# Three half tiles in a list of expert tiles: 16 of 512 places and three of 256 instead of 19 of 512

## The reference, cut to the stage that changes

The program runs a layer of attention and matrix products, a second one with rotary self-attention, and last a mixture of experts. Only this last stage changes. Here D = 256, HIDDEN = 768, four experts, two of them for each of the 8 × 512 tokens; all in float32.

## Time and profile before

| | |
|---|---|
| median of three runs | 2631.96 us (2631.0 to 2632.53) |
| profiled execution | 2624.02 us, span 2622.4 us |
| busy: PE, DVE, ACT, POOL | 2294.9, 1876.8, 1498.4, 933.3 us |
| stretch 2120 to 2300 us (whole tiles) | PE busy 178.15 of 180, granted clock 1.00 |
| stretch 2090 to 2120 us (first tile) | PE busy 19.32 of 30, granted clock 0.70 |
| first gate or up matmul of the experts | at 2102.55 us |
| one scatter of 128 rows (POOL L2506), mean | 1092 ns |
| one gather of 128 rows (POOL L2491), mean | 1062 ns |

### The profile page before, as it was taken

One profiled execution on the slowest core, in us unless ns is written; L12 is line 12 of the kernel. 1 busy time (PEld: TensorE's weight loads), 2 busy tenths in 40 slices (PEclk: granted clock), 3 DMA queues, 4 the chain that ended last, 5 costly groups with the idle time before them and its releaser, 6 DMA issues. The chain is left out here.

```text
span 2622.4 us, 46014 instructions
## 1 busy us (share of the span) xinstructions
PE 2294.9 (88%) x15521; PEld 1556.4 (59%) x15589; DVE 1876.8 (72%) x3594; ACT 1498.4 (57%) x2725; POOL 933.3 (36%) x1035
## 2 busy tenths in 40 slices
PE   2899999999996785999999687899997599999997
PEld 1677777777775453333333243555554488888886
DVE  7877888787774885888888476677774556666664
ACT  3777677777773342777777321566664444545453
POOL 3555455555543113011111111223334235445453
PEclk8999999999998997899999788899998699999999
DMA  7444344444442785333332033322220434544442
GB/s 178 101 89 101 89 96 95 98 93 97 89 90 67 242 254 175 105 115 98 98 98 72 23 96 96 85 70 70 78 70 26 141 126 145 149 141 150 147 146 48
DMA packets 215448, 284.95 MB, mean 109 GB/s; under 512 B 49439, under 2 KB 127520, under 8 KB 215232
## 3 DMA queue, kind: packets, MB, share of 16 engines
q1 hardware_dynamic: 198816, 247.45, 33.8%
q0 software_dynamic: 15936, 34.14, 5.3%
q10 hardware_dynamic: 480, 0.59, 0.1%
HBM read 156.15 MB, written 64.55 MB: 84 GB/s over the span
## 5 line engine op out<-in xcount | busy, mean ns | idle before, releaser
L386 POOL TENSOR_SCALAR l_row_probs<-l_row_probs,l_sums_inv 128x384 f32<-128x384 f32 (+2 forms) x384 | 364.2, 963 | 389.6 <-DVE l_sums_inv L509 389.6
L1146 DVE TENSOR_REDUCE l_maxes<-l_ps 128x2 fp32r<-128x1024 f32 x256 | 311.3, 1222 | 70.2 <-PE l_ps L1024 60.4
L1199 ACT ACTIVATE l_probs<-l_ps 128x1024 f32<-128x1024 f32 x256 | 258.0, 1022 | 92.3 <-PE l_ps L1063 91.9
L604 ACT ACTIVATE l_row_probs<-l_ps,l_minus_max 128x512 f32<-128x512 f32 (+3 forms) x512 | 262.9, 537 | 12.5 <-DVE l_minus_max L492 12.4
L1146 DVE TENSOR_REDUCE sa_maxes<-sa_ps 128x2 fp32r<-128x1024 f32 (+3 forms) x256 | 204.0, 821 | 85.7 <-PE sa_ps L1032 85.6
L492 DVE TENSOR_REDUCE l_minus_max<-l_ps 128x1 f32<-128x512 f32 (+3 forms) x512 | 218.1, 485 | 47.1 <-PE l_ps L742 47.0
L1199 ACT ACTIVATE sa_probs<-sa_ps 128x1024 f32<-128x1024 f32 (+1 forms) x192 | 165.8, 878 | 83.0 <-PE sa_ps L1072 83.0
L738 PE MATMUL l_ps<-l_K,l_Q 128*128 128x256 f32 (+2 forms) x512 | 204.6, 400 | 0.2 <-ACT l_row_probs L604 0.2
L756 PE MATMUL l_ps<-ident,l_row_probs 128*128 128x128 f32 x1280 | 165.0, 276 | 7.4 <-POOL l_row_probs L386 3.9
L740 PE MATMUL l_ps<-l_K,l_Q_hi 128*128 128x256 f32 (+2 forms) x512 | 166.8, 326 | 0.0
L629 ACT ACTIVATE l_probs<-l_ps 128x1024 f32<-128x1024 f32 x128 | 132.5, 1035 | 57.2 <-PE l_ps L756 57.2
(11 more groups left out here) (370 smaller groups left out, 5736.1 us busy)
## 6 DMA issues: line engine op xcount, KB each, us to landing
ex_raw<-in_L_ffn_w_dram SPq DMA_DIRECT2D x171, 256.0 KB, 3.5
l_K<-l_K_hi SPq DMA_DIRECT2D x256, 128.0 KB, 2.3
l_Q<-l_Q_hi SPq DMA_DIRECT2D x128, 128.0 KB, 2.3
l_Q<-l_Q_lo SPq DMA_DIRECT2D x128, 128.0 KB, 2.3
l_QS<-l_q SPq DMA_DIRECT2D x192, 64.0 KB, 2.2
sa_QS<-sa_q SPq DMA_DIRECT2D x192, 64.0 KB, 2.3
l_KS<-l_k SPq DMA_DIRECT2D x186, 64.0 KB, 2.2
l_v<-kv_V SPq DMA_DIRECT2D x8, 1024.0 KB, 6.6
```

The costliest lines, as they stand in the source:

```text
L386: pool.tensor_scalar(part, part, sums_inv[:, n % 2, qt:qt + 1], None, ALU.mult).then_inc(scaled, 1)
L604: act.activation(row_probs[:, n % 2, to:to + w], ps[:, at:at + w], ACT.Exp, bias=minus_max[:, n % 2, qt:qt + 1], accum_out=sums[:, n % 2, ...
L1146: dve.tensor_reduce(self.maxes[:, n % 3, slot:slot + HALF + 1:HALF], ps[:, to:to + 2 * BANK].rearrange("p (e m) -> p e m", e=2)[:, :, off: ...
L1199: act.activation(self.probs[:, n % 4, :, to:to + w], ps[:, at:at + 2 * BANK].rearrange("p (e m) -> p e m", e=2)[:, :, 0:w], ACT.Exp, scale ...
```

```diff
-    SLOT_TILES = 2 * B * S // ROWS + 3
-    COLS = SLOT_TILES * RT
+    WHOLE = 2 * B * S // ROWS
+    SLOT_TILES = WHOLE + 3
+    COLS = WHOLE * RT + 3 * HALF // P
+    ORDER = [WHOLE, *range(WHOLE // 2), WHOLE + 1, *range(WHOLE // 2, WHOLE), WHOLE + 2]
+    def tiles_of(cls, j):
+        return cls.RT if cls.ORDER[j] < cls.WHOLE else cls.HALF // P
...
+            if i == 1:
+                pe.wait_ge(wg_ld, 32)
             if i:
                 gate(i - 1)
...
-        step(dve.tensor_reduce(self.tiles[:, 0, 2:], self.over[:, :, :], AX, ALU.add))
+        step(dve.tensor_reduce(self.halves[:, :], self.over[:, :, :], AX, ALU.add))
+        step(dve.tensor_reduce(self.tiles[:, 0, 0, 2:], self.over[:, :, 1::2], AX, ALU.add))
+        step(dve.tensor_scalar(self.turn[:, :], self.tile_no[:, self.WHOLE:], -1.0, float(self.WHOLE + 2), ALU.mult, ALU.add))
...
+        step(dve.tensor_tensor(self.odd[:, :, :], self.odd[:, :, :], self.shift[:, :].unsqueeze(1).to_broadcast([P, G, E]),
+                               ALU.mult))
+        step.wait()
+        step(dve.tensor_tensor(self.pos[:, :, :], self.pos[:, :, :], self.odd[:, :, :], ALU.add))
...
-                for t in range(RT):
+                for t in range(tiles_of(j)):
                     pool.indirect_dma_start(taken[:, j % 2, t, :], None, rows, offset(route.take, j, t)).then_inc(row_ld[j % 2], 16)
...
-            pe.wait_ge(small_ld, 32)
-            route.pe_logits(pe, XP, ident, wg)
+            route.pe_logits(pe, XP, ident, wg, small_ld)
...
-                                       x[:, j % 2, c * ROWS:(c + 1) * ROWS], start=(k == 0), stop=(k == len(passes) - 1))
+                                       x[:, j % 2, c * ROWS:c * ROWS + P * tiles_of(j)], start=(k == 0), stop=(k == len(passes) - 1))
...
-                act.activation(h_hi[:, m % 2, :], h[:, m % 2, :], ACT.Copy).then_inc(h_hi_ready, 1)
+                act.activation(h_hi[:, m % 2, 0:P * tiles_of(j)], h[:, m % 2, 0:P * tiles_of(j)], ACT.Copy).then_inc(h_hi_ready, 1)
...
-                dve.tensor_tensor(h[:, m % 2, :], gated[:, m % 2, :], ps[:, GB + 512 * (m % 2):GB + 512 * (m % 2) + ROWS],
+                w = P * tiles_of(j)
+                dve.tensor_tensor(h[:, m % 2, 0:w], gated[:, m % 2, 0:w], ps[:, GB + 512 * (m % 2):GB + 512 * (m % 2) + w],
                                   ALU.mult).then_inc(h_ready, 1)
```

More of the change, by code:

```diff
@@ L2128, with column_of, tiles_before, tiles_like @@
 class Routing:
-    ROWS = 512
+    ROWS, HALF = 512, 256
     RT = ROWS // P
-    SLOT_TILES = 2 * B * S // ROWS + 3
-    COLS = SLOT_TILES * RT
+    WHOLE = 2 * B * S // ROWS
+    SLOT_TILES = WHOLE + 3
+    COLS = WHOLE * RT + 3 * HALF // P
+    ORDER = [WHOLE, *range(WHOLE // 2), WHOLE + 1, *range(WHOLE // 2, WHOLE), WHOLE + 2]
+    @classmethod
+    def tiles_of(cls, j):
+        return cls.RT if cls.ORDER[j] < cls.WHOLE else cls.HALF // P
+    @classmethod
+    def column_of(cls, j):
+        k = cls.ORDER[j]
+        return cls.RT * k if k < cls.WHOLE else cls.RT * cls.WHOLE + (k - cls.WHOLE) * cls.HALF // P
+    @classmethod
+    def tiles_before(cls, j):
+        return sum(cls.tiles_of(i) for i in range(j))
+    @classmethod
+    def tiles_like(cls, j):
+        return sum(cls.tiles_of(i) for i in range(j % 2, j + 1, 2))
     def __init__(self, nc, stack, sem, ps, free):
@@ L2149, in __init__ @@
         self.run = sb("run", [P, 2, G // 2 + G, E])
-        self.MOST = B * S // self.ROWS
+        self.MOST = B * S // self.HALF
         self.at_tile, self.over = sb("at_tile", [P, self.MOST]), sb("over", [P, E, self.MOST])
-        self.tiles = sb("tiles", [P, 3, 2 + E])
+        self.tiles = sb("tiles", [P, 3, 2, 2 + E])
         self.tile_no, self.past = sb("tile_no", [P, self.SLOT_TILES]), sb("past", [P, self.SLOT_TILES, E - 1])
@@ L2155, in __init__ @@
         self.four, self.is_expert = sb("four", [P, E]), sb("is_expert", [P, self.SLOT_TILES, E])
-        self.pos, self.far = sb("pos", [P, G, E]), sb("far", [P, G, E])
+        self.halves, self.turn = sb("halves", [P, E]), sb("turn", [P, 3])
+        self.before_half, self.no_half = sb("before_half", [P, 3, E]), sb("no_half", [P, 3])
+        self.rows_whole, self.base = sb("rows_whole", [P, E]), sb("base", [P, E])
+        self.fourth, self.shift = sb("fourth", [P, E]), sb("shift", [P, E])
+        self.pos, self.far, self.odd = (sb(n, [P, G, E]) for n in ("pos", "far", "odd"))
         self.slot, self.slot_no = sb("slot", [P, G, 2]), sb("slot_no", [P, G, 2], I32)
@@ L2188, in pool_tables @@
         pool.memset(self.run[:, :, :, :], 0.0).then_inc(built, 1)
-        pool.memset(self.tiles[:, :, :], 0.0).then_inc(built, 1)
+        pool.memset(self.tiles[:, :, :, :], 0.0).then_inc(built, 1)
         pool.memset(self.better[:, :, :, :], 0.0).then_inc(built, 1)
@@ L2197, in pool_tables @@
         n = 8
-        for dst, count, step in ((self.lanes, P, 1), (self.columns, self.COLS, 1), (self.at_tile, self.MOST, self.ROWS),
+        for dst, count, step in ((self.lanes, P, 1), (self.columns, self.COLS, 1), (self.at_tile, self.MOST, self.HALF),
                                  (self.tile_no, self.SLOT_TILES, 1), (self.four, self.E, 1)):
@@ L2216, in dve_norm, with pe_logits @@
             norm.scale(dve, XP, g, self.scaled)
-    def pe_logits(self, pe, XP, ident, wg):
+    def pe_logits(self, pe, XP, ident, wg, wg_ld):
         def gate(i):
@@ L2323, in dve_slots @@
         step.wait()
-        step(dve.tensor_reduce(self.tiles[:, 0, 2:], self.over[:, :, :], AX, ALU.add))
+        step(dve.tensor_reduce(self.halves[:, :], self.over[:, :, :], AX, ALU.add))
+        step(dve.tensor_reduce(self.tiles[:, 0, 0, 2:], self.over[:, :, 1::2], AX, ALU.add))
+        step(dve.tensor_scalar(self.turn[:, :], self.tile_no[:, self.WHOLE:], -1.0, float(self.WHOLE + 2), ALU.mult, ALU.add))
         step.wait()
-        step(dve.tensor_tensor(self.tiles[:, 1, 2:], self.tiles[:, 0, 2:], self.tiles[:, 0, 1:1 + E], ALU.add))
+        step(dve.scalar_tensor_tensor(out=self.tiles[:, 0, 1, 2:], in0=self.tiles[:, 0, 0, 2:], scalar=-2.0,
+                                      in1=self.halves[:, :], op0=ALU.mult, op1=ALU.add))
@@ L2327, in dve_slots @@
+        step(dve.tensor_scalar(self.tile_no[:, :], self.tile_no[:, :], float(self.WHOLE), None, ALU.min))
         step.wait()
-        step(dve.tensor_tensor(self.tiles[:, 2, 2:], self.tiles[:, 1, 2:], self.tiles[:, 1, 0:E], ALU.add))
+        step(dve.tensor_tensor(self.tiles[:, 1, :, 2:], self.tiles[:, 0, :, 2:], self.tiles[:, 0, :, 1:1 + E], ALU.add))
         step.wait()
-        first = self.tiles[:, 2, 1:1 + E]
+        step(dve.tensor_tensor(self.tiles[:, 2, :, 2:], self.tiles[:, 1, :, 2:], self.tiles[:, 1, :, 0:E], ALU.add))
@@ L2331, in dve_slots @@
+        step.wait()
+        first, halves_before, halves_to = self.tiles[:, 2, 0, 1:1 + E], self.tiles[:, 2, 1, 1:1 + E], self.tiles[:, 2, 1, 2:2 + E]
+        ranks = self.ps[:, self.RANK:self.RANK + n].rearrange("p (g e) -> p g e", e=E)
         step(dve.tensor_tensor(self.past[:, :, :], self.tile_no[:, :].unsqueeze(2).to_broadcast([P, self.SLOT_TILES, E - 1]),
                                first[:, 1:E].unsqueeze(1).to_broadcast([P, self.SLOT_TILES, E - 1]), ALU.is_ge))
-        step(dve.scalar_tensor_tensor(out=self.pos[:, :, :], in0=first.unsqueeze(1).to_broadcast([P, G, E]),
-                                      scalar=float(self.ROWS), in1=self.run[:, src, pad - 1:pad - 1 + G, :],
-                                      op0=ALU.mult, op1=ALU.add))
+        step(dve.tensor_tensor(self.before_half[:, :, :], self.turn[:, :].unsqueeze(2).to_broadcast([P, 3, E]),
+                               halves_to.unsqueeze(1).to_broadcast([P, 3, E]), ALU.is_ge))
@@ L2336, in dve_slots @@
+        step(dve.tensor_scalar(self.rows_whole[:, :], self.tiles[:, 0, 0, 2:], float(self.ROWS), None, ALU.mult))
+        step(dve.tensor_scalar(self.base[:, :], first, float(self.ROWS), None, ALU.mult))
+        step(dve.tensor_scalar(self.fourth[:, :], halves_before, 3.0, None, ALU.is_ge))
+        step(dve.tensor_tensor(self.pos[:, :, :], self.run[:, src, pad - 1:pad - 1 + G, :], ranks, ALU.add))
         step.wait()
         step(dve.tensor_reduce(self.expert[:, :], self.past[:, :, :], AX, ALU.add))
-        ranks = self.ps[:, self.RANK:self.RANK + n].rearrange("p (g e) -> p g e", e=E)
@@ L2339, in dve_slots @@
-        step(dve.tensor_tensor(self.pos[:, :, :], self.pos[:, :, :], ranks, ALU.add))
+        step(dve.tensor_reduce(self.turn[:, :], self.before_half[:, :, :], AX, ALU.add))
+        step(dve.tensor_tensor(self.fourth[:, :], self.fourth[:, :], halves_before, ALU.add))
+        step(dve.tensor_tensor(self.shift[:, :], self.rows_whole[:, :], self.base[:, :], ALU.add))
+        step(dve.tensor_tensor(self.odd[:, :, :], self.pos[:, :, :], self.rows_whole[:, :].unsqueeze(1).to_broadcast([P, G, E]),
+                               ALU.is_ge))
@@ new lines, in dve_slots @@
+        step.wait()
```

(64 more changed lines are left out.)

## The result

The changed kernel takes 2594.07 us (median of four runs, 2589.22 to 2598.43) against 2631.48 us before: ratio 0.9857, 95% interval 0.9837 to 0.9877, or 37.4 us less. In its profiled execution (2598.43 us) the part ahead of the experts, which is the same program, took 11.1 us longer than in that of before, so stretches are compared here and not spans.

A forecast was written before the change was run, and what follows sets the result against it. TensorE was taken to set the pace in the experts, with the ring limiting half tiles that have splits. Three half tiles save 35 us, early transposes 2.3, routing steps cost 3: net about -34, so 2597 us, range 2588 to 2608.

The forecast's parts named there:

- TensorE's half piece: In a half tile, each of six hidden pieces takes TensorE about 2.1 us, half of a whole piece; 13 us a tile.
- The ring: In half tiles, product, rounding, split and subtraction take about 2.6 us a piece; tile 18 us with sums and copies, saving 8.
- The first tile: At the experts' start, the half tile saves 8 us, and 4 for two gathers fewer and half the transposes and copies.
- The last tile: No splits left: saves 13 us on TensorE and 3.5 at the end, less 1.5 waiting on its gathered sums.
- Routing: Ahead of the experts' tiles, transposes starting early gain 2.3 us; some fifteen more VectorE steps before the lists cost 3 us.
- The way to slower: Gaps in half tiles drop TensorE's clock, two whole tiles then run at half speed: +50 us, 2648 us; chance slower 0.02.

## Why the prediction was right, and where its terms were off

The main cause of the 37.4 us is the halved width of three tiles' compute. In the kernel before, computing three of its 19 tiles on half their columns, with all lists, gathers and scatters kept, gave 2598.1 us against 2630.5 (ratio 0.9874), and its stretch from the first gate matmul to the end of the last down matmul was 473.2 us, the same as the changed kernel's; before it was 508.7 us. The forecast of 2597 us rested on this, and 2594 us was measured.

- **TensorE's half piece.** Forecast: 2.1 us for a hidden piece of a half tile. Measured: 1.42 us of gate and up matmuls and 0.73 us of down matmuls, 2.15 us.
- **The ring.** Forecast: split (0.84 us), subtraction (0.96), product and rounding on ScalarE and VectorE turn in 2.6 us a piece and hold a half tile to 18 us, a gain of 8. The ring is there: with three half tiles side by side the products came 2.51 us apart (2.87 us with a copy between), and with the split cut to half its columns 2.15 us. In the changed kernel VectorE took 17.8 us from the first product of the middle half tile to the first of the next tile, so as the ring's own time the 18 us were right. But the half tile cost the kernel only 15.4 us and gained 11.2 us. The step that was off, and made the gain 3.2 us too small, is to charge the tile with all of the ring's time: the whole tile before it took VectorE 1.6 us less than a usual one (24.96 instead of 26.60 us) and the whole tile behind it 0.8 us less (25.79). A whole tile's piece (4.2 us on TensorE) is longer than the ring's turn, so the ring starts on the half tile early (its first product came 3.00 us after the one before, not 4.20) and catches up behind it (3.65 us between the first two products of the next tile, not 4.43). The likely reason why TensorE does not stand meanwhile is that it has two pieces' buffers to run ahead in; around the middle half tile only two waits above 0.3 us are left, of 0.76 and 0.73 us. The run-ahead itself was not tried by changing the buffers.
- **Why one engine's delay reaches the other.** The Trainium skill, "TensorE: Matmul & The Clock Gate", section "Architectural detail: the array is 16× 32×32, not 1× 128×128", says that the queues of ScalarE and VectorE are strictly first in, first out. The trace agrees: with the half tiles side by side ScalarE had finished a Silu at 2345.40 us (2345.03 + 0.37), but VectorE's product with it began at 2347.83, behind additions that had waited 1.32 us for gathered sums and behind a subtraction.
- **The first tile.** Forecast: 8 us for the half tile and 4 for fewer gathers and half the transposes and copies ahead of it. Measured: 12.1 us in the stretch of the first tiles and 3.9 of the 4.9 us ahead of it, 16.0 in all. The clock helped: TensorE worked at 1.2 GHz for 3.4 us after its first gate matmul (granted 0.50 from 2108 to 2112 us, 0.99 from 2112 to 2125), and for 5.4 us before the change. The same page of the Trainium skill, section "What's actually happening", says that the default is the throttled clock and that activity releases it; the trace agrees, with 10.9 us of idle time ahead of the first tile's transposes. Two microseconds less at half speed are worth about 1 us (an estimate); with the 11.2 us of a half tile between whole ones that makes 12.2.
- **The last tile.** Forecast: 13 us on TensorE, 3.5 at the end, less 1.5 for late sums, 15 in all. Measured: 12.3 + 2.6 = 14.9. The total fits by luck, as both gains were smaller and the wait for the sums did not come: the changed kernel gathers two blocks of sums for this tile. With four, in the kernel that had only the compute halved, they landed 3.3 us after the last down matmul.
- **Routing.** Forecast: 2.3 us gained by earlier transposes, 3 us lost to more VectorE steps. Measured: the scores were ready 2.8 us sooner after the start of the stage, and the VectorE steps from the scores to the marks took 12.74 us instead of 10.25, 2.5 more; the shorter lists, which the forecast left out, gave back 0.6.
- **What the sum lacked.** The mechanism was right in the main, but that the total came out so near is luck, because two misses cancel: the half tiles and the start gave some 9 us more than forecast, and 6.3 us were lost after the last scatter, where the span ended 11.2 us after the end of its issue instead of 4.9. That part goes with the smaller number of indirect DMAs and not with the half tiles: with 18 spare gathers added, which bring the number back to 228 from 210, it was 4.7 us and the one execution took 2586.0 us; with 18 memsets in their place 10.9 us and 2591.0 us. Why the number matters stayed open.
- **The way to slower.** The fear that gaps in half tiles drop TensorE's clock did not come true in the changed kernel: granted 1.00 from 2336 to 2354 us and from 2565 to 2582 us. It did where half tiles stood side by side with the splitting halved: 3.17 us of idle time, then 0.50 from 2342 to 2346 us. Even there it lasted 5.7 us, not the two whole tiles of the forecast.
- **Where the half tiles stand** matters. First, in the middle and last: 2594.1 us. After 4, 8 and 12 whole tiles: 2602.7 us, because the shorter start (about 4 us) and end (2.6 us) are lost and the stretch from the first gate matmul to the end of the last down matmul is 1.9 us longer. Side by side: 2607.6 us, with this stretch 4.9 us longer.

## What to carry to other kernels

When one dimension of a tile is halved, list what is not halved (here weight splits and the round trip of gathered sums) and ask whether it turns slower than the halved engine. The long tiles around a short one can take up part of that time (here 2.4 of 17.8 us); where several short ones stand in a row they can't. Put the short tiles where their latency is exposed, at the start and the end. Compare a kernel's end as well as its middle: a stretch behind the last useful instruction can eat a seventh of the gain (here 6.3 of some 43 us).

## What was not expected of the hardware

- From the end of the last scatter's issue to the end of the span: 4.9 us in both kernels with the old lists and 228 indirect DMAs, 11.2 to 11.6 us in four kernels with the new lists and 210, 4.7 us with the new lists and 18 spare gathers, 10.9 us with 18 memsets. Nearly all of the difference is in one instruction, a DRAIN that the trace has on GpSimd behind its last scatter: 2.68 us in both kernels with the old lists, 8.72 us in all five with 210 indirect DMAs, the spare memsets among them, 2.51 us with the spare gathers.
- In the two kernels that got a spare tile in SBUF, with the spare gathers and with the spare memsets, whole tiles took 26.48 and 26.23 us instead of 26.60, and twelve gate and up matmuls 2.75 us instead of 2.81, with the granted clock of TensorE where it was. Whether the addresses of the tiles behind the spare one did this was not tried.
- With the half tiles side by side TensorE was idle for 2.35 us and its clock stayed at 1.00 (granted from 2346 to 2350 us); in the kernel with half the splitting it was idle for 3.17 us, and 0.50 followed.
